# A four-stage transformer and stencil pipeline on one core: all engine queues reordered, the last iteration written out

**Profiler page.** One profiled execution on the slowest core, in us unless ns is written; L12 is line 12 of the kernel. 1 busy time (PEld: TensorE's weight loads), 2 busy tenths in 40 slices (PEclk: granted clock), 3 DMA queues, 4 the chain that ended last, 5 costly groups with the idle time before them and its releaser, 6 DMA issues.

```text
span 2034.9 us, 42752 instructions
## 1 busy us (share of the span) xinstructions
PE 1929.8 (95%) x13120; PEld 1582.6 (78%) x13120; DVE 1420.9 (70%) x4523; ACT 1415.7 (70%) x3717; POOL 1461.3 (72%) x1194
## 2 busy tenths in 40 slices
PE   4899999999999999999999999999999999999985
PEld 3577888887888888888888778888788788888764
DVE  4777767776766876777777776777676787676542
ACT  1677676777777677777677767677767767777751
POOL 1658777777877778877777877777887777887763
PEclk9899999999999999999999999999999999999998
DMA  6333324343333343333333332433333334333230
GB/s 212 135 124 126 135 88 147 120 138 133 116 108 126 120 148 128 120 118 107 135 133 128 124 135 87 148 120 132 139 116 101 133 120 148 123 121 116 103 117 11
DMA packets 113031, 251.28 MB, mean 123 GB/s; under 512 B 19426, under 2 KB 83170, under 8 KB 96610
## 3 DMA queue, kind: packets, MB, share of 16 engines
q1 hardware_dynamic: 112850, 250.82, 35.9%
q10 hardware_dynamic: 144, 0.02, 0.0%
HBM read 242.42 MB, written 8.39 MB: 123 GB/s over the span
## 4 chain that ended last, share of the span: by engine, by line
POOL 40%; issue 30%; POOLq 26%; DVE 2%; PE 1%; DVEq 1%; ACT 0%
POOL bias L402 23%; POOL x_bias L408 4%; POOLq L1160 3%; POOL rstdB L397 3%; POOLq L1183 3%; POOL x L408 3%; POOL y L1132 3%; POOLq L1185 2%; POOLq L1187 2%; POOLq L1142 2%; POOLq L1144 2%; POOLq L1136 2%; POOL prod L405 2%; POOLq L1169 2%; POOLq L1140 2%
## 5 line engine op out<-in xcount | busy, mean ns | idle before, releaser
L402 POOL TENSOR_TENSOR bias<-mask_far,bias 128x512 f32<-128x512 f32 x512 | 693.6, 1373 | 26.5 <-POOLq L180 20.7
L297 ACT ACTIVATE probs<-probs,neg_max 128x256 f32<-128x256 f32 x1024 | 509.3, 499 | 230.3 <-DVE neg_max L360 227.9
L360 DVE CUSTOM_DVE_ANT_0 probs<-ST,bias 128x256 f32<-128x256 f32 x1024 | 382.7, 419 | 154.7 <-PE ST L244 148.1
L208 PE MATMUL ST<-ident,probs 128*128 128x128 f32 x2048 | 278.2, 274 | 2.1 <-ACT probs L297 2.1
L405 POOL TENSOR_TENSOR prod<-coef,y 128x512 f32<-128x512 f32 x192 | 252.5, 1315 | 28.6 <-issue 10.4
L208 PEld LDWEIGHTS ST<-ident,probs 128*128 128x128 f32 x2048 | 243.7, 142 | 33.0 <-ACT probs L297 4.4
L236 PE MATMUL G<-w_ff,hidden 128*128 128x256 f32 x1024 | 241.3, 385 | 0.0
L230 PE MATMUL G<-hT,w_ex 128*128 128x256 f32 x1024 | 236.6, 379 | 0.8 <-ACT hT L679 0.8
L230 PE MATMUL G<-hT,w_ff 128*128 128x256 f32 x1024 | 231.8, 385 | 5.5 <-ACT hT L290 1.1
L236 PE MATMUL G<-w_ex,hidden 128*128 128x256 f32 x1024 | 234.6, 382 | 0.0
L230 PEld LDWEIGHTS G<-hT,w_ff 128*128 128x128 f32 x1024 | 193.5, 191 | 38.8 <-ACT hT L290 13.3
(11 more groups left out here) (180 smaller groups left out, 3573.6 us busy)
## 6 DMA issues: line engine op xcount, KB each, us to landing
bias<-in_fside SPq DMA_DIRECT2D x128, 1024.0 KB, 4.8
w_ex<-in_L_cond_Wi SPq DMA_DIRECT2D x32, 1024.0 KB, 7.4
w_ex<-in_L_cond_Wo SPq DMA_DIRECT2D x32, 1024.0 KB, 9.1
ex_rows<-in_ex_rows SPq DMA_DIRECT2D x32, 384.0 KB, 4.4
xT<-in_xT SPq DMA_DIRECT2D x32, 256.0 KB, 2.8
x<-in_x SPq DMA_DIRECT2D x32, 256.0 KB, 2.7
out<-res SPq DMA_DIRECT2D x32, 256.0 KB, 2.2
mask_u<-in_mask SPq DMA_DIRECT2D x32, 64.0 KB, 1.8
```

The costliest lines, as they stand in the source:

```text
L208: last = pe.transpose(dst[:, c, r * P:(r + 1) * P], src[:, r, c * P:(c + 1) * P], ident[:, :])
L297: return act.activation(p, p, ACT.Exp, scale=-1.0, bias=neg_max[:, h % 2, r, h:h + 1], accum_out=denom[:, r, column(h):column(h) + 1])
L360: return dve.tensor_tensor_reduce(out=probs[:, h % RING, r, :], in0=ST[h % HEADS_PER_GROUP][:, r, :], in1=bias[:, h // HEADS_PER_GROUP % B ...
L402: return pool.tensor_tensor(out=t, in0=mask_far[:, :, :], in1=t, op=ALU.subtract)
```

**Old kernel.**

| | us |
|---|---|
| median of 3 runs (lowest, highest) | 2038.17 (2037.02, 2039.58) |
| the profiled execution's own time | 2036.75 |
| its span in the trace | 2034.9 |
| PE busy | 1929.8 (95%), 13120 matmuls |
| PE weight loads (overlap PE) | 1582.6 (78%) |
| DVE busy | 1420.9 (70%) |
| ACT busy | 1415.7 (70%) |
| POOL busy | 1461.3 (72%) |
| HBM read / written | 242.42 MB / 8.39 MB, 123 GB/s |

**Computes.**

```python
# layer 0: modulated layer norms (over S and D together), two matmuls
h = silu(scale * norm(x) + shift) @ W_in + b_in
x = silu(scale * norm(h) + shift) @ W_out + b_out + x
# layer 1: attention with bias and mask, then a feed-forward
n = ln(x) * (1 + scale) + shift
p = softmax(where(mask, -inf, (n @ Wq + bq) @ (n @ Wk + bk).T / 4 + attention_bias))
x = x + (p @ (n @ Wv + bv)) @ Wo + bo
x = x + gelu2((ln(x) * g2 + beta2) @ W1 + b1) @ W2 + b2
# layer 2: one of 8 experts per batch
r = gelu(x @ Wi[e] + bi[e]) @ Wo[e] + bo[e] + x
f = ln(r) * gamma[e] + beta[e]
# layer 3: a stencil step; first and second differences along both axes
df = -(grad(A0 * f, 1) + grad(A1 * f, 2)) + 0.5 * (grad2(B0 * f, 1) + grad2(B1 * f, 2) + 2 mixed terms of B2 * f)
out = maximum(f + df * dt, 0)
```

**Patch.** The order of instructions in the loop body is new on every engine. On PE, `values(1)` and `scores(2)` go from the end of a body to the beginning of the next one, behind `values(0)`; the expert's `hidden_part` calls stand together instead of between the transposes, and so do the transposes of four heads; `w_q` comes before `w_k`; the mean of the first norm is taken in G1 instead of G0, and x1T, the projection, `w_in`, the feed-forward and the expert's output go to other G banks; the stencil comes right behind the feed-forward. ScalarE's, VectorE's, GpSimd's and SyncE's lists are permuted to match (mask of head 11, the exponential of head 7's second half and the copies of heads 4 to 7 pass to the next body, the bias of x is made at the end of the body).

The last of the bodies that drain the pipeline is replaced by code of its own: the expert's output in two banks, one for each 128 rows, read as each is done; affine, products and differences on VectorE instead of GpSimd; the stencil as 16 f32 matmuls, started by `second`, instead of 32 with operands split in two fp32r parts.

The diff, cut to parts of PE's list and the new functions:

```diff
         def tensor_body(pe, front, attention, tail, last):
 
-            if attention is not None:
-                pe.wait_ge(act2_ready, 1)
-                row_major(pe, G[1], gate, w_out).then_inc(mm2_done, 1)
-                settle(pe, act2_ready, 1)
-            if tail is not None:
-                pe.wait_ge(exp_done, 9)
-                transposes(pe, ST[0], probs[:, 0, :, :]).then_inc(probsT_done, 1)
+            if tail is not None:
+                pe.wait_ge(probsT_ready, 2)
+                values(pe, 1)
+                scores(pe, 2).then_inc(scores_done, 1)
             if last is not None:
                 pe.wait_ge(ex1_loaded, 16)
                 pe.wait_ge(x3T_ready, 1)
                 hidden_part(pe, G[0], w_ex1, x3T, 0).then_inc(ex1_done, 1)
                 settle(pe, x3T_ready, 1)
                 settle(pe, ex1_loaded, 16)
-            if tail is not None:
+            if attention is not None:
+                pe.wait_ge(act2_ready, 1)
+                row_major(pe, G[1], gate, w_out).then_inc(mm2_done, 1)
+                settle(pe, act2_ready, 1)
+            if again(last):
+                pe.wait_ge(stencil_read, 1)
+            if last is not None:
+                hidden_part(pe, G[2], w_ex1, x3T, 1).then_inc(ex1_done, 1)
+            if again(last):
+                settle(pe, stencil_read, 1)
+            if attention is not None:
+                pe.wait_ge(mm2_read, 1)
+            if last is not None:
+                hidden_part(pe, G[1], w_ex1, x3T, 2).then_inc(ex1_done, 1)
...
-                settle(pe, ex2_loaded, 16)
+                pe.wait_ge(ex_hidden_ready, 4)
+            if attention is not None:
+                pe.wait_ge(xn_ready, 1)
+                transposes(pe, G[0], x0).then_inc(x1T_done, 1)
+                settle(pe, xn_ready, 1)
             if tail is not None:
                 pe.wait_ge(inv_ready, 1)
                 inverse_rows(pe, 0).then_inc(inv_rows_done, 1)
-            if again(front):
-                pe.wait_ge(moments1_ready, 1)
-                pe.matmul(G[0][:, 0, 0:2], mean_w[:, :], stat4[:, 0:2], start=True, stop=True).then_inc(stats1_done, 1)
-                settle(pe, moments1_ready, 1)
-            if last is not None:
-                pe.wait_ge(ex_hidden_ready, 3)
-            if attention is not None:
-                pe.wait_ge(xn_ready, 1)
-                transposes(pe, G[2], x0).then_inc(x1T_done, 1)
-                settle(pe, xn_ready, 1)
-            if last is not None:
-                pe.wait_ge(ex_hidden_ready, 3)
-                output_part(pe, G[1], w_ex2, 0, 1)
-                settle(pe, ex_hidden_ready, 3)
-                output_part(pe, G[1], w_ex2, 1, 0)
-                output_part(pe, G[1], w_ex2, 1, 1).then_inc(ex2_done, 1)
+            if last is not None:
+                pe.wait_ge(ex_hidden_ready, 4)
+                output_part(pe, G[2], w_ex2, 0, 1)
+                settle(pe, ex_hidden_ready, 4)
+                output_part(pe, G[2], w_ex2, 1, 0)
+                output_part(pe, G[2], w_ex2, 1, 1).then_inc(ex2_done, 1)
+            if attention is not None:
+                pe.wait_ge(x1T_ready, 1)
+                feature_major(pe, G[0], w_q, x1T).then_inc(q_done, 1)
+                settle(pe, x1T_ready, 1)
...
+            if last is not None:
+                pe.wait_ge(ex2_read, 1)
+            if attention is not None:
+                feature_major(pe, G[2], w_k, x1T).then_inc(k_done, 1)
+            if last is not None:
+                settle(pe, ex2_read, 1)
+            if tail is not None:
+                pe.wait_ge(attnT_ready, 1)
                 values(pe, 2)
...
+                row_major(pe, G[2], x1T, w_v).then_inc(v_done, 1)
...
+                output_part(pe, G[1], w_ff2, 1, 0)
+                output_part(pe, G[1], w_ff2, 1, 1).then_inc(ff2_done, 1)
+            if last is not None:
+                pe.wait_ge(second_parts_ready, 1)
+                stencil(pe, G[2]).then_inc(stencil_done, 1)
+                settle(pe, second_parts_ready, 1)
             if attention is not None:
                 pe.wait_ge(exp_done, 5)
                 transposes(pe, ST[0], probs[:, 4, :, :]).then_inc(probsT_done, 1)
-            if tail is not None:
-                output_part(pe, G[1], w_ff2, 1, 0)
-                output_part(pe, G[1], w_ff2, 1, 1).then_inc(ff2_done, 1)
-            if attention is not None:
                 pe.wait_ge(exp_done, 6)
                 transposes(pe, ST[1], probs[:, 5, :, :]).then_inc(probsT_done, 1)
                 pe.wait_ge(exp_done, 7)
                 transposes(pe, ST[2], probs[:, 6, :, :]).then_inc(probsT_done, 1)
+            if tail is not None:
+                pe.wait_ge(x3_ready, 1)
+                transposes(pe, G[0], x3).then_inc(x3T_done, 1)
+                settle(pe, x3_ready, 1)
+            if attention is not None:
                 pe.wait_ge(exp_done, 8)
                 transposes(pe, ST[3], probs[:, 7, :, :]).then_inc(probsT_done, 1)
                 values(pe, 0)
-                pe.wait_ge(probsT_ready, 2)
-                scores(pe, 2).then_inc(scores_done, 1)
-            if last is not None:
-                pe.wait_ge(second_parts_ready, 1)
-                stencil(pe, G[2]).then_inc(stencil_done, 1)
-                settle(pe, second_parts_ready, 1)
-            if tail is not None:
-                pe.wait_ge(x3_ready, 1)
...
+        def tensor_end(pe):
+
+            pe.wait_ge(ex1_loaded, 16)
+            pe.wait_ge(x3T_ready, 1)
+            for j, dst in enumerate((G[0], G[1], ST[0], ST[3])):
+                hidden_part(pe, dst, w_ex1, x3T, j).then_inc(ex1_done, 1)
+            pe.wait_ge(ex_hidden_ready, 1)
+            pe.wait_ge(ex2_loaded, 16)
+            for r in range(CH):
+                output_part(pe, ST[1 + r], w_ex2, r, 0)
+            pe.wait_ge(ex_hidden_ready, 3)
+            for r in range(CH):
+                output_part(pe, ST[1 + r], w_ex2, r, 1).then_inc(ex2_done, 1)
+            for n, (ready, m, t) in enumerate(((end_second, secondT, prod[:, 2, :, :]), (end_first, firstT, diff[:, 0, :, :]))):
+                pe.wait_ge(ready, 1)
+                for r in range(CH):
+                    for k in range(CH):
+                        last = pe.matmul(end_rows[r], m[:, k, r * P:(r + 1) * P].bitcast(f32), t[:, k, :], start=n == 0 and k == 0, stop=n == 1 and k == CH - 1)
+            last.then_inc(stencil_done, 1)
+
+        def scalar_end(act):
+
+            act.wait_ge(x3T_done, 1)
+            act.activation(x3T[:, :, :], G[0][:, :, :], ACT.Copy).then_inc(x3T_ready, 1)
+            act.wait_ge(ex_cols_loaded, 16)
+            for j, src in enumerate((G[0], G[1], ST[0], ST[3])):
+                act.wait_ge(ex1_done, j + 1)
+                last = gelu(act, src, ACT.Gelu, ex_cols, j)
+                if j:
+                    last.then_inc(ex_hidden_ready, 1)
+
+        def vector_end(dve, b):
+
+            dve.tensor_copy(dt[:, :], dt_all[:, bass.ds(b, 1)])
+            dve.wait_ge(x3_bias_ready, 1)
+            for r in range(CH):
+                dve.wait_ge(ex2_done, r + 1)
+                dve.tensor_tensor(out=y[:, r, :], in0=ST[1 + r][:, r, :], in1=x3_bias[:, r, :], op=ALU.add)
+                dve.drain()
+                dve.bn_stats(out=statB6[:, 2, r, :], in_=y[:, r, :])
+            dve.drain()
+            for r in range(CH):
+                dve.bn_aggr(out=statB2[:, 2, r, :], in_=statB6[:, 2, r, :])
+            dve.drain()
+            dve.tensor_scalar(varB[:, 2, :], statB2[:, 2, :, 1], 1e-12, None, ALU.add).then_inc(var5_ready, 1)
+            for r in range(CH):
+                dve.scalar_tensor_tensor(out=y[:, r, :], in0=y[:, r, :], scalar=statB2[:, 2, r, 0:1], in1=ex_rows[:, 1, :], op0=ALU.subtract, op1=ALU.mult)
+            dve.drain()
+            dve.wait_ge(rstd5_ready, 1)
+            for r in range(CH):
+                dve.scalar_tensor_tensor(out=f[:, r, :], in0=y[:, r, :], scalar=rstdB[:, 2, r:r + 1], in1=ex_rows[:, 2, :], op0=ALU.mult, op1=ALU.add)
+            dve.drain()
+            product(dve, 2, K_SECOND).then_inc(end_second, 1)
+            product(dve, 0, K_MIXED)
+            product(dve, 1, K_ROW)
+            edge_products(dve)
+            dve.drain()
+            dve.tensor_tensor(out=diff[:, 0, :, 1:DIM - 1], in0=prod[:, 0, :, 2:DIM], in1=prod[:, 0, :, 0:DIM - 2], op=ALU.subtract)
+            edge_sums(dve)
+            dve.drain()
+            dve.tensor_tensor(out=diff[:, 0, :, :], in0=diff[:, 0, :, :], in1=prod[:, 1, :, :], op=ALU.subtract).then_inc(end_first, 1)
+            for dst, k in ((gate, K_RIGHT), (half_w, K_LEFT), (h1, K_MIDDLE)):
+                dve.tensor_tensor(out=dst[:, :, :], in0=coef[:, k, :, :], in1=f[:, :, :], op=ALU.mult)
+            dve.drain()
+            dve.tensor_tensor(out=diff[:, 1, :, 1:DIM - 1], in0=gate[:, :, 2:DIM], in1=half_w[:, :, 0:DIM - 2], op=ALU.add)
+            dve.drain()
```

(29 more changed lines are left out.)

**Outcome.** Slower: a run takes 5.2% more time than it did.

| | before | after |
|---|---|---|
| median, us (lowest, highest) | 2037.73 (2037.02, 2039.58) | 2144.24 (2141.8, 2145.94) |
| ratio, 95% interval | | 1.052 [1.0503, 1.0536] |
| PE busy, us | 1929.8 (95%) | 1957.7 (91%) |
| DVE / ACT / POOL busy | 70 / 70 / 72% | 66 / 65 / 67% |
| one iteration, us (mean of ten) | 60.46 | 63.89 |

The change made the kernel 5.2% slower. An iteration is the distance between two starts of the `w_out` matmuls: (1521.59 - 916.99) / 10 before, (1549.05 - 910.16) / 10 after. The 3.43 us, times some 32 iterations, are about 110 us; the end gave about 10 us back.

The account below looks back on a forecast made before the run. The prediction took TensorE to bound the loop, busy 393.1 of 400 us. From 2038.2 us it took 19 us for gaps and switches and 10 us for the end, giving 2009 us, range 1984 to 2032 us.

Parts of the forecast that it names:

- TensorE bounds the loop, so only gaps and switches matter: In the loop: TensorE is busy 393.1 of 400 us, the matmuls stay, so only gaps and switches can go.
- 0.6 us less per iteration, 19 us in all: In the loop: gaps and switches together save 0.6 us in each of about 32 iterations, 19 us.
- 0.4 us of gaps: TensorE's gaps in the loop: moving copies and keys away from their readers wins about 0.4 us of about 1.05 us per iteration.
- 0.2 us of switches: TensorE in the loop: joining the second values call and its scores to the first saves two switches, 0.2 us per iteration.
- The end gives 10 us: After the expert's last matmul: the chain written out on VectorE takes near 13.5 us instead of 23.6 us, removing 10 us.
- The strongest way to the other side: In the loop: a new 0.6 us semaphore wait per iteration on keys or a G bank gives 2047 us; slower: 10%.

Follow-up runs that it names:

- the run with the later splits: The changed kernel with the second difference's two splits moved on ScalarE and VectorE behind the exponentials and logits of head 6, load order left alone: 2179.69 us, 1.0703.

**Why the prediction was wrong.**

**The main cause.** The kernel went from 2037.7 to 2144.2 us because SyncE's new list sends a 1 MB bias block about 9.7 us after its buffer is free (0.3 us in the kernel before), and the block then lands in 8.0 us instead of 4.8 us. That list puts small expert rows ahead of it, which wait for GpSimd, and another 1 MB weight; SyncE works through its list in order. GpSimd idles for the block in every iteration, 4.29 us in the one shown and up to 5.2 us, and through its products ScalarE (4.1 us), VectorE (5.9 us) and at last TensorE (1.50 us for `gate`, three smaller waits ahead of it) fall behind. With that one load moved ahead of the expert's rows and weight, and nothing else changed, the changed kernel took 2066.3 us: 78 us of the loss came back. How much of them is the late issue and how much the slower landing, no run separates. The same order put into the kernel before cost 42 us (2080.5 us), though there the block is read later.

**The second cause** was hidden behind the first. On GpSimd the new list puts two masks right behind the second norm's deviation, at the moment when VectorE uses it, and VectorE's pair of instructions then takes 2.62 us instead of 0.74 us. With the load first and the masks put behind GpSimd's differences for the stencil, one of which went ahead of the deviation again, the changed kernel took 2015.8 us. One such mask alone, put there in the kernel before, cost 41 us (2078.3 us). It is the place that costs, not the overlap as such: in that fastest kernel another pair of the same shape takes 2.79 us beside GpSimd and `gate` takes 1.75 us, as in the changed kernel, and TensorE waits for neither.

**TensorE bounds the loop, so only gaps and switches matter: the step that failed.** The prediction took 393.1 us of PE work in 400 us for a limit that the new order would keep, added up what it might win, and put the new lists of GpSimd and SyncE at nothing without a reason. The limit was true of the old order and not of the new: PE was busy for 374.6 us of 400 us in the changed loop, and its waits rose from 1.0 to 3.8 us per iteration. A list at 98% busy has waits that end just in time, and the prediction did not follow the producers behind them. The lists of SyncE and GpSimd are in the whole diff, and the load's new place behind a wait for GpSimd could be seen there.

**0.6 us less per iteration, 19 us in all: the sum came close for another kernel, and partly by luck.** With both causes mended an iteration takes 59.80 us, 0.66 us less than 60.46 us. But the prediction had it as 0.4 us of gaps, won by moving the keys away from their readers, and 0.2 us of switches. TensorE's waits between 500 and 1700 us (in total, times, longest), first in the kernel before, then in the mended one:

```profile
PE G L208 <- DVE xn L355: 10.7, 20, 0.5
PE C L259 <- DVE inv_wide L382: 9.7, 20, 0.7
```

```profile
PE G L275 <- DVE attnT L966: 9.9, 20, 0.5
PE ST L245 <- DVE k_half L368: 8.3, 20, 0.4
```

The two old waits went, and two new ones came, one of them for the keys: 1.0 us of listed waits became 0.9 us. All of TensorE's idle time there fell from 23.2 to 19.3 us in 1200 us, 0.2 us per iteration. So about 0.45 us came from shorter busy time, fewer switches among it, and the two parts were nearly the other way round. That a switch costs something is in the rows (1.99 us for eight matmuls behind narrow ones, 1.89 us behind full ones); the Trainium skill, TensorEngine Tiling (Array Packing), section Key Properties, says that changing the tiling mode drains TensorE, and the trace agrees: eight matmuls behind a gap take the same 1.99 us.

Nor did the 0.66 us reach the time in full: against the kernel before with the new end alone (2027.05 us) the mended one is 11.2 us faster. Over 28 iterations of the loop it gains 17.9 us, but filling the pipeline takes 8.7 us more up to the same `w_out` matmuls (200.26 us against 191.60 us). The prediction multiplied by 32 and had no term for the filling.

**The end gives 10 us: right.** From the expert's last matmul to the result it went from 23.5 to 13.1 us (forecast: 23.6 to about 13.5 us). A product took 0.69 us on VectorE there, as assumed. Put alone into the kernel before the new end gave 2027.05 us, 11 us less than the 2038.24 us beside it.

**The strongest way to the other side, a new wait in each iteration for 2047 us: right in kind, far too small.** It allowed 0.6 us on the keys or a G bank. The keys did get a wait of 0.42 us, but the mended kernel has it too and is faster than the old one. The loss was 3.43 us per iteration and came from a load and from GpSimd.

**Why 4.29 us on GpSimd are 3.43 us in the time.** GpSimd is only 72% busy, so a wait there looks harmless. But the load waits for GpSimd's work on the expert's result, this waits for TensorE's expert matmuls, and these stand behind `w_out` and so behind `gate`, which waits for GpSimd's products. It is a ring of waits through the load, GpSimd, VectorE and TensorE, and what lengthens it lengthens each iteration. Against the mended kernel (59.80 us) the changed one is 4.09 us longer per iteration, nearly the whole wait. This reading fits the runs but is not shown by itself: no run cut the ring at another place.

**A rival that fell.** That VectorE and ScalarE stand too early in front of the late product was not the cause: with their two instructions moved behind head 6 the kernel took 2179.7 us. Three waits of 1.25 us together vanished, two of 0.64 us together came, the wait for `gate` grew from 1.50 to 2.28 us and more, and the matmuls behind it ran at a lower clock. TensorE's own new order is cleared by the mended kernel, which has it and is faster than the old.

**What to carry to other kernels.**

When an order is laid out anew, read the DMA queue's list like an engine's: for each load, when its buffer is free, which wait stands ahead of it in the list, and how many bytes go out just before it. Then look at what runs on GpSimd at the moment when VectorE does a short operation that TensorE waits for. Share of busy time (72% on GpSimd) says nothing on either; the ring of waits from one iteration to the next does. And mend the first cause before judging the rest: the second one here showed only when the first was gone, and the new order was worth its 0.66 us only without both.

**What the runs showed of the hardware.**

- VectorE's f32 `tensor_scalar` on 128x256, twice from SBUF to SBUF, took 0.73 to 0.74 us with GpSimd idle, 1.66 us when a GpSimd mask of 1.26 us had started 0.07 us earlier, and 2.62 us when two masks of 2.54 us together had. One instruction of the pair took 0.41 us alone and 1.34 to 1.36 us behind a mask: in the first case one of the two was held up, in the second both. A held-up instruction ended 0.15 us behind its mask. The Trainium skill, SBUF — State Buffer, section SBUF: two separate sides, says that VectorE in its two-port mode and GpSimd hold the shared port pair exclusively, and that the one that comes second is blocked for the whole instruction; these rows agree in the main (0.15 us is less than the 0.41 us that the instruction takes alone), and they show that a second mask can take its turn ahead of VectorE's second instruction. The masks themselves were not held up (1.26 us, and 2.54 us for two).
- A load of 1 MB landed in 4.8 us when alone and in 8.0 us with another 1 MB load issued 0.6 us and 384 KB of rows 1.7 us ahead of it, and two more loads (256 KB and 1 MB) within 1.8 us behind it. With the same two ahead and the next load only 5 us later, in the kernel before with SyncE's new order, it landed in 7.9 us.
- In the run with the later splits the granted clock was 0.53 of full speed, near the 1.2 GHz level, in the 3 us after a gap of 2.28 us on TensorE, and `w_out`'s eight matmuls took from 2.85 to 3.78 us in most iterations instead of 1.99 us. Not every such gap did it: those before 1254.16 and 1578.37 us, of 2.29 us each, were followed by 1.99 us. In the changed kernel a gap of 1.50 us left the clock at 1.00, and none of its gaps in this place (1.47 to 1.69 us) was followed by more than 1.99 us.
